# First attention of a fused Perceiver block: scores as three fp32r products, later tiles in pairs

## The diff under test

From tile 4 on (counted from 0) the scores are sums of three fp32r products, of q's and k's hi and lo parts. GpSimd makes these parts in nine splits of 128 x 512 elements, each a copy to fp32r and a subtraction. Tile 4 waits for one split of q and two of k, tile 8 for two of q and six of k, tile 12 for all three of q. The subtraction for `wkv_lo[1]` moves from GpSimd to VectorE, in two parts, at steps 13 and 14 of its loop over the keys. From tile 8 on the order goes by pairs: transposes of the odd tile of the pair before, two tiles' scores, transposes of the even tile of the pair before (`2p-2`), two quarters of the values; the orders of ScalarE and VectorE follow. One copy of VectorE (`acc`) becomes a maximum of a value with itself. The second attention keeps its order up to its last tiles' bookkeeping.

```diff
@@ -118,6 +119,8 @@
         wo0 = new("wo0", [P, 8, D])
         r_k = region(4 * 4 * B * S)
         kT0 = place("kT0", [P, 2, B * S], F32, r_k)
+        kT0_lo = place("kT0_lo", [P, 2, B * S], F32R, r_k)
+        kT0_hi = place("kT0_hi", [P, 2, B * S], F32R, r_k + 4 * 2 * B * S)
         wdn = place("wdn", [P, E1 + 1, D], F32, r_k)
 
         kT1 = place("kT1", [P, KT, B * S], F32, r_k)
@@ -137,7 +140,10 @@
         r_p = region(4 * 3 * S)
         prob = place("prob", [P, 3, S], F32, r_p)
         wq0 = place("wq0", [P, KT, H0 * D0], F32, r_p)
-        qT0 = new("qT0", [P, B, H0, T])
+        r_q = region(4 * B * H0 * T)
+        qT0 = place("qT0", [P, B, H0, T], F32, r_q)
+        qT0_lo = place("qT0_lo", [P, B, H0, T], F32R, r_q)
+        qT0_hi = new("qT0_hi", [P, B, H0, T], F32R)
         rw0 = new("rw0", [P, KT, E0])
         b2 = new("b2", [P, D])
         wq1 = new("wq1", [P, KT, 2 * D])
@@ -366,9 +372,28 @@
                     ctx_lo_part(3, 0)
                     ctx_lo_part(3, 1)
 
-            pool.wait_ge(sem("wkv_split1"), 1)
-            pool.tensor_tensor(wkv_lo[1][:], wkv_raw[1][:], wkv_hi[1][:].bitcast(F32),
-                               ALU.subtract).then_inc(sem("wkv_split1"), 1)
+            def split(hi, lo, whole, name, n):
+
+                then(pool, pool.tensor_copy(hi, whole), name, 2 * n + 1)
+                pool.tensor_tensor(lo, whole, hi.bitcast(F32), ALU.subtract).then_inc(sem(name), 1)
+
+            def split_q(n, b, hs):
+
+                split(qT0_hi[:, b, hs], qT0_lo[:, b, hs], qT0[:, b, hs], "q_split0", n)
+
+            def split_k(n, pairs, keys):
+
+                split(kT0_hi[:, pairs, keys], kT0_lo[:, pairs, keys], kT0[:, pairs, keys], "k_split0", n)
+
+            pool.wait_ge(sem("qT0"), 4)
+            split_q(0, 0, slice(8, 16))
+            for n in range(2):
+                split_k(n, slice(1, 2), slice(512 * n, 512 * n + 512))
+            split_q(1, 1, slice(0, 8))
+            for n in range(4):
+                pool.wait_ge(sem("kT0"), S // 256 + n + 1)
+                split_k(2 + n, slice(0, 2), slice(S + 256 * n, S + 256 * n + 256))
+            split_q(2, 1, slice(8, 16))
 
             for name in ROOTS[1:]:
                 rsqrt(name)
...
@@ -486,13 +512,18 @@
                     pe.wait_ge(sem("kT0"), NCTX // 2)
                 if i >= 2:
                     pe.wait_ge(sem("exp0"), i - 1)
+                if i in (4, 8, 12):
+                    pe.wait_ge(sem("q_split0"), i // 2)
+                    pe.wait_ge(sem("k_split0"), 4 if i == 4 else 12)
                 pair, odd = divmod(r // 2, 2)
-                for c in range(S // 512):
-                    at = 64 * ((odd + c) % 2)
-                    mm = pe.matmul(scores(0, i)[:, c * 512:(c + 1) * 512],
-                                   qT0[at:at + 64, b, 2 * r:2 * r + 2, :],
-                                   kT0[at:at + 64, pair, b * S + c * 512:b * S + (c + 1) * 512],
-                                   start=True, stop=True)
+                parts = [(qT0, kT0)] if i < 4 else [(qT0_hi, kT0_hi), (qT0_lo, kT0_hi), (qT0_hi, kT0_lo)]
+                for n, (q, k) in enumerate(parts):
+                    for c in range(S // 512):
+                        at = 64 * ((odd + c) % 2)
+                        mm = pe.matmul(scores(0, i)[:, c * 512:(c + 1) * 512],
+                                       q[at:at + 64, b, 2 * r:2 * r + 2, :],
+                                       k[at:at + 64, pair, b * S + c * 512:b * S + (c + 1) * 512],
+                                       start=(n == 0), stop=(n == len(parts) - 1))
                 mm.then_inc(sem("score0"), 1)
 
             def score1(i):
@@ -580,19 +611,39 @@
                 if part == 3:
                     mm.then_inc(sem(f"pv{l}"), 1)
 
+            def values(l, n):
+
+                g, part = divmod(n, 4)
+                if part == 0:
+                    inv_spread(l, g)
+                pv(l, g, part)
+
             def attention(l):
-                for i in range(TILES + 6):
-                    if i < TILES and (l == 1 or i >= 2):
+
+                for i in range(2 * PAIRS_FROM[l]):
+                    if l == 1 or i >= 2:
                         score(l, i)
                     if l == 1 and i == 1:
                         v1_mm(14, 15)
-                    if 2 <= i < TILES + 2:
+                    if i >= 2:
                         p_turn(l, i - 2)
                     if i >= 6:
-                        g, part = divmod(i - 6, 4)
-                        if part == 0:
-                            inv_spread(l, g)
-                        pv(l, g, part)
+                        values(l, i - 6)
+                for p in range(PAIRS_FROM[l], TILES // 2):
+                    if p > PAIRS_FROM[l]:
+                        p_turn(l, 2 * p - 3)
+                    score(l, 2 * p)
+                    score(l, 2 * p + 1)
+                    p_turn(l, 2 * p - 2)
+                    values(l, 2 * p - 6)
+                    values(l, 2 * p - 5)
+                if PAIRS_FROM[l] < TILES // 2:
+                    p_turn(l, TILES - 3)
+                p_turn(l, TILES - 2)
+                values(l, TILES - 6)
+                p_turn(l, TILES - 1)
+                for n in range(TILES - 5, TILES):
+                    values(l, n)
 
             oT_flat = oT[:].rearrange("p k b t -> p (k b t)")[:, 0:D]
 
...
@@ -871,17 +922,25 @@
                 act.activation(inv_all[:, 0:n], inv_bank(g)[:, 0:n], ACT.Copy).then_inc(sem("inv_all"), 1)
 
             def attention(l):
-                for i in range(TILES + 4):
-                    if i >= 10 and i % 4 == 2:
+                pairs = 2 * PAIRS_FROM[l]
+                for i in range(pairs):
+                    if i in (10, 14):
                         inv_read(l, (i - 10) // 4)
-                    if i == TILES + 3:
-                        inv_read(l, 3)
-                    if 2 <= i < TILES + 2:
+                    if i >= 2:
                         pt_even(l, i - 2)
-                    if i < TILES:
-                        exp(l, i)
+                    exp(l, i)
                     if l == 1 and i < 2:
                         v1_copy(14 + i)
+                for i in range(pairs, TILES):
+                    if i in (10, 14):
+                        inv_read(l, (i - 10) // 4)
+                    if i > pairs:
+                        pt_even(l, i - 3)
+                    exp(l, i)
+                for i in range(TILES - (2 if pairs == TILES else 3), TILES):
+                    pt_even(l, i)
+                inv_read(l, 2)
+                inv_read(l, 3)
 
             loaded(act, "wkv0")
             act.activation(wkv_hi[0][:], wkv_raw[0][:], ACT.Copy).then_inc(sem("wkv_split0"), 1)
@@ -1061,8 +1120,8 @@
                     dve.wait_ge(sem(f"inv_spread{l}"), g)
                 link(dve.reciprocal(rsum[:], sums[:, l, 4 * g:4 * g + 4]))
                 if l == 0:
-                    ins = dve.tensor_copy(acc[:].rearrange("p (j d) -> p j d", j=4),
-                                          rsum[:].unsqueeze(2).to_broadcast([P, 4, D0]))
+                    spread = rsum[:].unsqueeze(2).to_broadcast([P, 4, D0])
+                    ins = dve.tensor_tensor(acc[:].rearrange("p (j d) -> p j d", j=4), spread, spread, ALU.max)
                 else:
                     ins = dve.tensor_tensor(acc[:, 0:P].rearrange("p (j d) -> p j d", j=4),
                                             rsum[:].unsqueeze(2).to_broadcast([P, 4, 2 * D1]),
...
@@ -1096,19 +1155,34 @@
                          "pv_read1", g + 1)
 
             def attention(l):
-                for i in range(TILES + 7):
-                    if i < TILES and (l == 1 or i >= 2):
+                for i in range(2 * PAIRS_FROM[l]):
+                    if l == 1 or i >= 2:
                         row_max(l, i)
                     if l == 1 and i == 1:
                         dve.tensor_tensor(x_bias[:], xs[:], row("bo1"), ALU.add).then_inc(sem("x_bias0"), 1)
-                    if i == TILES + 1:
-                        inv_sum(l, 3)
-                    if 2 <= i < TILES + 2:
+                    if i >= 2:
                         pt_odd(l, i - 2)
-                    if i >= 5 and i % 4 == 1 and i < TILES:
+                    if i in (5, 9, 13):
                         inv_sum(l, (i - 5) // 4)
-                    if i >= 10 and i % 4 == 2:
+                    if i in (10, 14):
                         pv_read(l, (i - 10) // 4)
+                for p in range(PAIRS_FROM[l], TILES // 2):
+                    if p > PAIRS_FROM[l]:
+                        pt_odd(l, 2 * p - 3)
+                    row_max(l, 2 * p)
+                    row_max(l, 2 * p + 1)
+                    pt_odd(l, 2 * p - 2)
+                    if p in (4, 6):
+                        inv_sum(l, p // 2 - 1)
+                    if p in (5, 7):
+                        pv_read(l, (p - 5) // 2)
```

(18 more changed lines are left out.)

## What the kernel has to compute

```python
q = rmsnorm((latent @ wq.T).reshape(B, S_q, H, D), q_norm_w)
k = rmsnorm((inputs @ wk.T).reshape(B, S_kv, HK, D), k_norm_w)
v = (inputs @ wv.T).reshape(B, S_kv, HK, D)
...
scores = jnp.einsum('bkgqd,bksd->bkgqs', q, k)
attn = jax.nn.softmax(scores.astype(jnp.float32), axis=-1).astype(q.dtype)
out = jnp.einsum('bkgqs,bksd->bkgqd', attn, v)
...
return out @ wo.T
```

## The kernel as it stood

| | |
|---|---|
| median of three runs | 209.48 us (208.31 to 210.56) |
| the profiled execution, and its span | 208.51 us, 206.6 us |
| TensorE busy over the span | 194.4 us (94%), granted clock 1.0 |
| VectorE, ScalarE, GpSimd busy | 132.3, 110.7, 31.2 us |
| first attention, first scores to last values | 38.8 to 84.6 us |
| scores of tiles 4, 7, 8, 15 start at | 46.22, 53.38, 55.94, 74.78 us |
| of VectorE per tile | maximum 1.23 us, copy 0.68 us |
| of ScalarE per tile | exponential 1.11 us and its sum 0.19 us, copy 0.60 us |

### One profiled run, no edit

One profiled execution on the slowest core, in us unless ns is written; L12 is line 12 of the kernel. 1 busy time (PEld: TensorE's weight loads), 2 busy tenths in 40 slices (PEclk: granted clock), 3 DMA queues, 4 the chain that ended last, 5 costly groups with the idle time before them and its releaser, 6 DMA issues.

```text
span 206.6 us, 4434 instructions
## 1 busy us (share of the span) xinstructions
PE 194.4 (94%) x1752; PEld 144.1 (70%) x1752; DVE 132.3 (64%) x289; ACT 110.7 (54%) x226; POOL 31.2 (15%) x39
## 2 busy tenths in 40 slices
PE   7999999979999999999999999899999987799993
PEld 6667868544556567889887896355566765699992
DVE  2566475579677774145345826797989653487774
ACT  3664757789676765034346256897878513031120
POOL 1239995710000000021010010000000010100000
PEclk9999999999999999999999999999999999999999
DMA  6999000000000000491000000798000910000000
GB/s 180 393 424 360 5 3 3 0 0 3 0 3 0 3 0 3 128 426 59 0 0 3 2 2 0 305 419 349 0 3 20 351 67 0 3 0 2 0 3 25
DMA packets 4036, 18.32 MB, mean 89 GB/s; under 512 B 809, under 2 KB 1713, under 8 KB 2993
## 3 DMA queue, kind: packets, MB, share of 16 engines
q1 hardware_dynamic: 4016, 18.05, 22.6%
HBM read 17.91 MB, written 0.13 MB: 87 GB/s over the span
## 4 chain that ended last, share of the span: by engine, by line
PE 67%; issue 8%; DVE 8%; ACT 5%; POOL 4%; DMA 4%; SPq 2%; POOLq 0%; DVEq 0%
PE bank L570 7%; PE bank L532 7%; PE wide L492 7%; PE wide L511 6%; PE wide L610 5%; PE bank L420 5%; PE bank L437 5%; PE bank L610 4%; DMA ctx_raw<-in_ctxT 4%; PE bank L577 4%; PE bank L402 3%; DVE nmx L1053 3%; ACT prob L852 3%; POOL krs L344 2%; PE wide L697 2%
## 5 line engine op out<-in xcount | busy, mean ns | idle before, releaser
L1053 DVE TENSOR_REDUCE nmx<-wide 128x1 f32<-128x1024 f32 x32 | 39.1, 1224 | 13.8 <-PE wide L492 7.9
L852 ACT ACTIVATE prob<-wide,nmx 128x1024 f32<-128x1024 f32 x32 | 35.7, 1114 | 5.5 <-DVE nmx L1053 5.0
L532 PEld LDWEIGHTS bank<-consts,prob 64*128 64x128 f32 x480 | 19.1, 138 | 20.1 <-issue 17.9
L336 POOL TENSOR_TENSOR sm<-sm,half 128x1 f32<-128x1 f32 x8 | 4.4, 554 | 135.1 <-DVE sm L1000 129.7
L862 ACT ACTIVATE pt<-bank 128x512 f32<-128x512 f32 x30 | 17.9, 598 | 12.0 <-PE bank L532 11.8
L532 PE MATMUL bank<-consts,prob 64*128 64x64 f32 x480 | 20.5, 224 | 2.0 <-DVE pt L1080 0.8
L1080 DVE COPY pt<-bank 128x512 f32<-128x512 f32 x30 | 20.5, 682 | 0.9 <-PE bank L532 0.9
L492 PE MATMUL wide<-kT,qT 64*128 64x512 f32 x64 | 18.1, 641 | 1.4 <-ACT prob L852 0.8
L511 PE MATMUL wide<-kT,qT 64*128 64x512 f32 x64 | 17.8, 636 | 0.3 <-ACT prob L852 0.2
L344 POOL TENSOR_TENSOR krs<-kss,half 128x4 f32<-128x4 f32 x16 | 16.0, 1009 | 8.2 <-DVE kss L1036 8.2
L570 PE MATMUL bank<-pt,vals 128*64 128x256 f32 x128 | 16.5, 386 | 0.0
(11 more groups left out here) (213 smaller groups left out, 360.8 us busy)
## 6 DMA issues: line engine op xcount, KB each, us to landing
wgu<-in_wgu SPq DMA_DIRECT2D x1, 2304.0 KB, 15.7
wdn<-in_wdn SPq DMA_DIRECT2D x1, 2176.0 KB, 8.1
w<-in_w SPq DMA_DIRECT2D x2, 1024.0 KB, 7.8
wgu<-in_wgu SPq DMA_DIRECT2D x1, 2048.0 KB, 9.3
ctx_raw<-in_ctxT SPq DMA_DIRECT2D x3, 512.0 KB, 8.1
wq<-in_wq SPq DMA_DIRECT2D x1, 1024.0 KB, 7.2
wo<-in_wo SPq DMA_DIRECT2D x1, 1024.0 KB, 12.1
watt<-in_watt SPq DMA_DIRECT2D x1, 1024.0 KB, 4.8
```

The source lines that it names most:

```text
L532: mm = pe.transpose(turned_bank(l, i, x)[:, kt * T:(kt + 1) * T], prob[at, i % 3, kt * P:(kt + 1) * P], ident[at, at])
L852: act.activation(prob[:, i % 3], scores(l, i)[:], ACT.Exp, bias=nmx[:, l, i:i + 1], accum_out=sums[:, l, i:i + 1]).then_inc(sem(f"exp{l}"), 1)
L1053: dve.tensor_reduce(nmx[:, l, i:i + 1], scores(l, i)[:], AX.X, ALU.max, negate=True).then_inc(sem(f"nmx{l}"), 1)
```

## Expected

TensorE, without a gap at 2.57 us per tile, was taken to bound tiles 7 to 15 of the first attention. Wait 0.5, gain 2.4 and VectorE 0.2 summed to -1.7 us: 207.7 us, range 205.0 to 210.8.

## On the chip

Run time went down by 1.5%.

The changed kernel takes 206.3 us (median of four runs, 205.89 to 206.45) against 209.4 us before: ratio 0.985, 95% interval 0.982 to 0.988, so 2.5 to 3.7 us less. The profiled execution took 206.23 us, its span 204.4 us.

The account below looks back on a forecast made before the run.

Parts of the forecast that it names:

- a gain from tile 8 on: First attention, tiles 8 to 15: cheaper scores on TensorE win 8 x 0.3 = 2.4 us.
- waiting for GpSimd: Tile 8's scores wait for GpSimd's eighth split, done at about 56.4; costs 0.5 us beyond what tiles 4 to 7 win.
- the pace at which TensorE stops being the limit: First attention: time taken from TensorE is won until its pace falls to about 2.2 us per tile.
- The pair order: First attention: the pair order by itself takes away no work; no saving was counted for it.
- The products: Scores: six fp32r products take 0.7 to 0.8 us instead of 0.96, 0.2 to 0.3 won per tile, 2.4 to 3.6 over 12.
- The sum: Whole kernel: 0.5 - 2.4 + 0.2 = -1.7 us, with tiles 8 to 15 counted at 0.3 us each.
- what tiles 4 to 7 win: Four cheaper tiles would bring tile 8's start from 55.94 to 55; the wait for GpSimd loses this again.
- the narrow place: GpSimd's nine splits at 2.1 us each: in time for tile 4 (45.8 against 46.2), late for tile 8 (56.4 against 55).
- VectorE's part of wkv_lo: The wkv_lo subtractions on VectorE lie among the keys' work and may cost 0.2 us.
- The strongest rival: Scores: fp32r halves do not overlap, 1.4 us a tile, 0.4 more; about 214 us; slower by over 1% had chance 0.15.

## Afterwards

### Why the time came out 1.4 us below the forecast

Forecast was 207.7 us (205.0 to 210.8), measured 206.3. Of the 1.7 us forecast, 2.4 were a gain from tile 8 on, where 2.12 came, and 0.7 were losses (0.5 of waiting for GpSimd, 0.2 on VectorE) that did not come. The stage came out 2.37 us shorter, 0.7 more than forecast; the other 0.7 of the 1.4 us lies outside the stage (see what stays open). The main cause of the measured gain is that TensorE, which sets the pace of the first attention from tile 7 on, has less to do there, by two savings: three fp32r products instead of two fp32 ones (1.26 to 1.57 us of the stage) and fewer changes of kind by the pair order (0.80 to 1.11). The forecast had only the first.

| scores by (us, stage from first scores to output projection; time) | old order | pairs from tile 8 |
|---|---|---|
| two fp32 products | 45.77; 209.0 with the splits kept, 0.998 of before | 44.66; 207.5, 0.992 |
| three fp32r products | 44.20; 207.4, 0.989 | 43.40; 206.3, 0.985 |

The two do not add up in full (1.57 and 1.11 make 2.68, measured 2.37). Half of the missing 0.31 is in one place: in the pair of tiles 12 and 13 TensorE stood still for 0.15 us until VectorE and ScalarE had copied tile 10's transposes out; with fp32 products there is no such stop. The forecast had put the pace at which TensorE stops being the limit at about 2.2 us a tile; that pair ran at 2.29.

- **The pair order was taken to save nothing, since it removes no work. This step failed.** With fp32 products left as they were, the pair order alone shortened the stage by 1.11 us; on top of the three products it was worth 0.80. The same instructions take less when their kind changes less often: two tiles' scores back to back took 1.78 us instead of 2 x 0.96, two quarters of values 1.88 instead of 2 x 1.02. Two tiles passed in 4.79 us instead of 5.13. In two tiles there are four changes of kind instead of six, with the same number of waits in the program; what TensorE does at such a change no run shows.
- **The products were put at 0.7 to 0.8 us, winning 0.2 to 0.3 a tile. Mechanism right, size too high.** Alone in the old order they took 0.80 us against 0.96, so 0.16 a tile; in pairs 1.47 against 1.78 for two tiles, 0.155 a tile. The pace of 0.23 us for two products of different row halves was right, but the first two after other work take 0.32 to 0.34. The sum then took 0.3 a tile, the top of its own range. In the stage they were worth 1.57 us in the old order and 1.26 in pairs, all twelve tiles; from tile 8 on 1.31 and 1.00, where 2.4 had been counted. The order brought 0.81 to 1.12 there. That 2.4 forecast and 2.12 measured lie so near each other is luck: what the products fell short and what the order brought nearly cancel, which hid both errors.
- **Tile 8 was to wait for GpSimd until about 56.4, giving back what tiles 4 to 7 win. The wait did not come; the loss did, for another reason.** A split took 1.91 us, not 2.1 (copy 0.61, not 0.8), so the eighth was done at 55.45, and tile 8 did not come at 55 but at 56.32. The forecast counted all four cheaper tiles, though it had itself said that only from tile 7 on TensorE has no gap: tiles 4 to 6 are paced by VectorE's maximum (1.23 us) and copy (0.61 in the chain) with the transposes behind them. Counted from tile 0's scores, tile 8 came 0.25 us earlier, 0.09 of it by tiles 4 to 6. With fp32 products put back in tiles 4 to 7 the kernel took 206.26 us and the stage only 0.28 more.
- **GpSimd was seen as the narrow place, and it is, with little room.** The splits were done 1.03 us before tile 4's scores and 0.87 before tile 8's. With wkv_lo's subtractions put back ahead of the splits, tile 4 waited 1.95 us and the kernel took 208.5 us. Leaving them on GpSimd but behind the splits was not run.
- **VectorE's part of wkv_lo was put at 0.2 us. It cost nothing that shows.** Ahead of the attention the two operations (0.81 and 0.82 us) fell where VectorE had waited, and tile 0's scores kept the 0.63 us of delay that the kernel had 5 us earlier. They did lengthen GpSimd's root beside them, from 1.01 to 1.52 us, which was absorbed. The Trainium skill, page "SBUF — State Buffer", section "SBUF: two separate sides", says that a VectorE operation with two SBUF inputs and a GpSimd operation that reads SBUF lock each other out of a shared port; this trace agrees, in that both of the roots that overlap such an operation are the long ones and all three last ones are 1.01 us in the run with the subtractions on GpSimd.
- **The strongest rival was that fp32r halves do not overlap (214 us).** With all of a tile's products on the same 64 rows the kernel took 212.7 us; as written, the halves overlap. The Trainium skill, page "TensorE: Matmul & The Clock Gate", section "Part 3: Packing small matmuls — row/col tiling", states that matmuls on different row groups run concurrently; the starts agree, 0.23 us for two on different halves and 0.46 on the same.
- **What stays open.** The stage explains 2.37 of about 3.1 us between the medians. The two profiled executions differ by 2.28 us only (208.51 and 206.23): the changed one came to tile 0 0.63 us later. Another 0.40 lies in one tile of the second attention, where TensorE stopped inside its values in the profiled execution of the kernel before (2.60 us to the next scores instead of 2.13) with nothing in the profile that it waited for; the run with pairs and fp32 products shows such a stop of 1.01 us, so it comes and goes between executions. The rest of the 3.1 us lies between executions that were not profiled, and within the interval of 2.5 to 3.7. With products and order both undone and all else of the change kept, the kernel took 209.0 us, 0.998 of before with an interval that includes 1, so no third part of the change is shown to matter.

### What to carry to other kernels

Where TensorE sets the pace, read its rows by starts and compare the same group in different company: the first instructions after a change of kind cost 0.1 to 0.16 us more here, so an order that puts two groups of a kind together gains without removing work, if the buffers and the engines behind allow it. Before pricing a cheaper product by its number of tiles, look at which tiles the chain passes through TensorE at all; here three of twelve gave 0.09 us together. When helper work moves to an idle engine, compare its finishing times with the starts that need them: here 0.9 to 1.0 us of room, and missing it cost the wait and, in the profiled execution, 0.33 us more while the clock was low.

### What the runs showed of the hardware that was not expected

- Grouping alone: 16 instructions of values took 1.88 us in one run and 2.03 in two runs of eight; 16 transposes took 0.59 us behind scores and, between values and scores, 0.49 to 0.55.
- After TensorE had been idle for 1.95 us (to 49.37) its granted clock fell to 0.50, but only from about 50.5 us on, when the work had been going again for 1.1 us; it was back at 1.00 from 54 us on. The stage lost 2.44 us for a wait of 1.95. In five of ten executions of the same kernel the mean clock was 1.00, so there it did not fall.
- TensorE stopped for 1.01 us in the middle of a run of values, with no releaser in the profile, in one execution. DMA transfers were under way (their share was 0.89 during the stop), but the changed kernel passed the same place beside transfers without a stop; the cause was not looked for:

```profile
142.28 0.41 PE L608 MATMUL bank<-pt,vals 128*32 128x128 f32 x3 [1.01 <-issue]
```
